# Dense rows of a two-layer graph kernel: their stores and loads issued from ScalarE's queue in the layers

## What was changed

In the layers SP's program has no `bulk_step` any more. ScalarE issues each store behind its norms, after a wait for their completion, and each load a few slots of its program later, after a wait for the store that empties the slot. In the head of a layer (steps 30 and 31; layer 0 has none) the load of step k-1 stands behind the store of step k. The message stage is as it was.

```diff
@@ SP, the layers
             for j in range(2):
-                for k in range(K_H[j], K_M[j] - 1):
-                    bulk_step(k)
                 for n in range(SLOTS_ALL):
                     g, r = n // (R - 1), n % (R - 1) + 1
-                    if r == 2 and K_M[j] + g <= K_E[j]:
-                        bulk_step(K_M[j] + g - 1)
...
-                        if j == 1 and K_M[j] + g == K_E[j]:
-                            sp.wait_ge(b_norm2, BC + 1)
-                            sp.dma_start(out[BC * BR * P:N], slot(BC)[0:BREM, 0, :]).then_inc(bulk_out[BC % SLOTS], 16)
@@ ScalarE
+            def bulk_store(k):
+                b = (k - 1) % SLOTS
+                act.wait_ge(b_norm2, k)
+                act.dma_start(o_bulk[:, (k - 1) * BR:k * BR, :], slot(b)).then_inc(bulk_out[b], 16)
+
+            def bulk_load(k):
+                b, c = (k - 1) % SLOTS, k + SLOTS - 1
+                if c > BC:
+                    return
+                act.wait_ge(bulk_out[b], 16 * ((k - 1) // SLOTS + 1))
+                if c == BC:
+                    act.dma_start(slot(b)[0:BREM, 0, :], x[BC * BR * P:N]).then_inc(bulk_in[b], 16)
+                else:
+                    act.dma_start(slot(b), x_bulk[:, c * BR:(c + 1) * BR, :]).then_inc(bulk_in[b], 16)
...
                 for k in range(K_H[j], K_M[j] - 1):
                     bulk_step(k)
+                    bulk_store(k)
+                    if k > K_H[j]:
+                        bulk_load(k - 1)
...
                 k = K_M[j] - 1
                 if squared(k):
                     bulk_squares(k)
                 bulk_root(k)
+                if k > K_H[j]:
+                    bulk_load(k - 1)
                 rows_T(0)
...
                     if k <= K_E[j] and r == 1:
                         bulk_norm(k - 1, 1, range(BR // 2, BR))
+                    if k <= K_E[j] and r == 2:
+                        bulk_store(k - 1)
+                    if k <= K_E[j] and r == 4:
+                        bulk_load(k - 1)
                     if k < K_E[j] and r == 3 and squared(k):
                         bulk_squares(k)
...
                     if j == 1 and r == 3 and k == K_E[j]:
                         bulk_step(BC + 1, first=False)
+                        act.wait_ge(b_norm2, BC + 1)
+                        act.dma_start(out[BC * BR * P:N], slot(BC)[0:BREM, 0, :]).then_inc(bulk_out[BC % SLOTS], 16)
```

## The program it belongs to

```python
n = layernorm(x + segment_sum((x[src] @ W_node.T + edge_attr @ W_edge.T) @ W_msg.T, dst) / max(deg, 1))
h = n
for l in range(2):
    xw = einsum('nf,rfg->rng', h, W[l])              # 8 relations
    out_j, out_i = xw[edge_type, src], xw[edge_type, dst]
    alpha = segment_softmax(leaky_relu(out_i @ q[l] + out_j @ k[l], 0.2), dst)
    h = relu(segment_sum(alpha * out_j, dst) + bias[l])
out = layernorm(n + h)
```

## Where the time went without the edit

| | before |
|---|---|
| median of 3 runs | 969.32 us (958.32 to 999.42) |
| profiled execution | 959.4 us, its span 957.6 us |
| TensorE matmul busy | 693.4 us, 72% of the span |
| VectorE busy | 752.6 us, 79% |
| ScalarE busy | 566.7 us, 59% |
| GpSimd busy | 593.8 us, 62% |
| DMA queue of SP | 99.35 MB, 32.6% of 16 engines |
| DMA queue of ScalarE | 1.38 MB, 0.6% |
| mean granted TensorE clock | 0.825 |

### Its profile

One profiled execution on the slowest core, in us unless ns is written; L12 is line 12 of the kernel. 1 busy time (PEld: TensorE's weight loads), 2 busy tenths in 40 slices (PEclk: granted clock), 3 DMA queues, 4 the chain that ended last, 5 costly groups with the idle time before them and its releaser, 6 DMA issues.

```text
span 957.6 us, 10662 instructions
## 1 busy us (share of the span) xinstructions
PE 693.4 (72%) x3022; PEld 437.7 (46%) x3022; DVE 752.6 (79%) x1540; ACT 566.7 (59%) x1432; POOL 593.8 (62%) x506
## 2 busy tenths in 40 slices
PE   2646666656666579978999899726999878778840
PEld 2524444544444446544666445423656554434420
DVE  4877878795878887847998999667898878799960
ACT  1516665755566856745798767577777654433531
POOL 6577767676665088888880000048888885877774
PEclk9776675776767669987999799957999999899975
DMA  8374646573644423221653365523232521143210
GB/s 239 124 219 138 183 147 195 167 232 112 211 141 132 141 90 103 96 78 62 218 154 113 97 203 177 173 85 124 70 128 71 191 71 35 50 127 90 76 42 29
DMA packets 87738, 122.97 MB, mean 128 GB/s; under 512 B 14174, under 2 KB 66826, under 8 KB 87679
## 3 DMA queue, kind: packets, MB, share of 16 engines
q1 hardware_dynamic: 69455, 99.35, 32.6%
q0 software_dynamic: 15680, 21.55, 7.8%
q10 hardware_dynamic: 2544, 1.38, 0.6%
HBM read 87.79 MB, written 45.04 MB: 139 GB/s over the span
## 4 chain that ended last, share of the span: by engine, by line
PE 30%; DVE 26%; ACT 14%; issue 14%; POOL 6%; another core or an unknown queue 5%; DMA 3%; SPq 1%; DVEq 0%; POOLq 0%; ACTq 0%
PE ps_y L740 14%; POOL xs L489 5%; DVE work L1386 5%; DVE ys L1201 4%; ACT stage L825 4%; DVE st L1024 4%; DVE opT L1386 3%; PE ps_k L726 3%; PE ps_y L633 3%; PE ps_t L598 2%; ACT xd L853 2%; PE ps_y L634 2%; ACT opT L783 2%; DVE ys L1358 2%
## 5 line engine op out<-in xcount | busy, mean ns | idle before, releaser
L740 PE MATMUL ps_y<-work,wr 128*128 128x512 f32 (+1 forms) x528 | 240.5, 583 | 24.0 <-DVE work L1386 22.2
L489 POOL DMA_INDIRECT xs<-h_table,posI x98 | 131.9, 1346 | 159.9 <-DMA h_table<-ys 130.4
L825 ACT ACTIVATE stage<-stage,nm,rs 128x128 f32<-128x128 f32 x530 | 212.2, 482 | 11.8 <-DVE nm L1020 10.4
L489 POOL DMA_INDIRECT xs<-x_table,posI x98 | 136.8, 1396 | 60.9 <-DMA x_table<-xd 31.3
L1386 DVE SCALAR_TENSOR_TENSOR work<-typB,xs 128x896 f32<-128x896 uint8 x132 | 143.2, 1090 | 28.7 <-PE ps_y L740 17.9
L740 PEld LDWEIGHTS ps_y<-work,wr 128*128 128x128 f32 x528 | 99.7, 202 | 116.7 <-issue 68.3
L550 POOL DMA_INDIRECT out<-xd,outI x98 | 114.7, 1170 | 39.2 <-issue 28.6
L1024 DVE BATCH_NORM_STATS2 st<-stage 128x6 f32<-128x256 f32 x344 | 125.6, 419 | 14.5 <-DMA stage<-in_x 11.4
L489 POOL DMA_INDIRECT xs<-in_x,srcI x98 | 100.6, 1027 | 54.3 <-issue 27.5
L489 POOL DMA_INDIRECT xd<-in_x,dstG x98 | 107.9, 1101 | 38.5 <-issue 29.2
L740 PE MATMUL ps_y<-opT,wr 128*128 128x512 f32 (+1 forms) x256 | 114.1, 565 | 12.9 <-DVE opT L1386 12.6
(11 more groups left out here) (216 smaller groups left out, 1191.0 us busy)
## 6 DMA issues: line engine op xcount, KB each, us to landing
stage<-in_x SPq DMA_DIRECT2D x39, 640.0 KB
out<-stage SPq DMA_DIRECT2D x39, 640.0 KB
xs<-alpha_rows SPq DMA_DIRECT2D x28, 448.0 KB, 3.5
x_table<-xd SPq DMA_DIRECT2D x14, 448.0 KB
h_table<-ys SPq DMA_DIRECT2D x14, 448.0 KB, 3.3
work<-in_src SPq DMA_DIRECT2D x13, 448.0 KB
ys<-in_edge_attr SPq DMA_DIRECT2D x6, 896.0 KB
sameB<-same_rows SPq DMA_DIRECT2D x42, 112.0 KB
```

Source lines behind the costliest of these rows:

```text
L489: nc.gpsimd.indirect_dma_start(out=buf[:, t, :], out_offset=None, in_=table, in_offset=bass.IndirectOffsetOnAxis(ap=idx[:, t:t + 1], axis= ...
L740: mm = pe.matmul(ps_y[:, u, lo:hi], wr[:, r, :], rows, start=(r == 0), stop=(r == R - 1))
L825: ins = a.activation(row, row, ACT.Identity, bias=nm[:, h, n:n + 1], scale=rs[:, h, n:n + 1])
```

## Timing with the edit

Slower: a run takes 0.92% more time than it did.

| | before | after |
|---|---|---|
| median of 42 runs each | 968.22 us (956.79 to 1038.18) | 975.33 us (966.0 to 1052.02) |
| span of the profiled execution | 957.6 us | 970.2 us |
| first product of layer 0 | 348.4 us | 349.4 us |
| last product of layer 0 | 617.3 us | 616.9 us |
| first product of layer 1 | 653.2 us | 661.8 us |

The ratio is 1.0092, with a 95% interval of 1.0071 to 1.0113: 8.9 us slower, 6.9 to 10.9 (the ratio less one, times 968.22). Within 2%, but clear of the scatter.

What follows compares the result with a forecast made beforehand. TensorE, with VectorE close behind, was taken to bound the layers, and a chain through ScalarE the stretch between them. 7.6 + 2 - 2 gave about +8 us, less for scatter: 975 us, 8 in 10 between 961 and 990.

Steps and rivals of the forecast that it cites:

- The main cause: Head of layer 1: chunk 32's load, behind the store of step 31, goes out near 651.1 us instead of 642.53.
- The new wait: Head of layer 1: square root of step 32 near 659.5 us instead of 651.93, 7.6 us of new wait.
- the landing of the load: Head of layer 1: VectorE's statistics could begin 3.8 us after chunk 32's load is issued, near 654.9 us.
- The sum: Whole kernel: 7.6 + 2 - 2, about +8 us on the median, less for its scatter.
- The path: Head of layer 1: all 7.6 us count, as ScalarE's copy, TensorE's first product and the rest follow in order.
- ScalarE's issues: Outside the head: about 48 issues of 0.34 us, 16 us, and short store waits; about 2 us reach the path.
- SP's freedom: SP, freed of waits for norms, may send its spreads earlier, worth 2 us at most.
- the strongest way to the other side: Both layers: spreads VectorE needs, held by SP's norm waits, come free; gain exceeds the head's cost, time 950 us.
- The two guessed terms: Outside the head: about 2 us lost to ScalarE's issues and store waits, at most 2 us gained by earlier SP spreads.

## Looking back

### Why the prediction was right

**The main cause, foreseen.** The prediction said that the load of chunk 32, which SP had issued while ScalarE normalised step 31, would stand behind the store of step 31, and that the head of layer 1 would grow by this. It did. The load went out at 650.88 us instead of 642.53, and TensorE's first product of layer 1 moved from 653.2 to 661.8 us, 8.6 us, against a measured loss of 8.9 us (ratio 1.0092, 1.0071 to 1.0113). In the kernel before, with every store and load on SP and only the loads of the head in this later order, the ratio was 1.0086 (1.0023 to 1.0149, from three runs), and the two square roots of the head were 19.6 us apart instead of 9.6. In the changed kernel with that one load ahead of the norms of step 31, still issued by ScalarE, it was 1.001 (0.9978 to 1.0042).

**The size.** The new wait was put at 7.6 us, from the square root of step 32, forecast for 659.5 us instead of 651.93. It came at 660.31, 8.4 us later than before. The term that was too small is the landing of the load. I took 3.8 us from its issue to the first statistics, as the old order had it; in the new one it took 4.9 (650.88 to 655.77), while the 640 KB store of step 31, which had gone out 0.4 us earlier, may still have been on its way. In the old order a load of the dense rows never met a store of them in flight, as SP waited for the store before it. From the first statistics to the square root it took 4.5 us (655.77 to 660.31), near the 4.6 of the forecast, and not the 5.6 of the kernel before (646.33 to 651.93), where ScalarE's squares stood behind its norms of step 31:

```profile
649.41 1.26 ACT L823 ACTIVATE stage<-stage,rs 128x128 f32<-128x128 f32 x4
...
650.58 0.29 ACT L832 ACTIVATE junk<-stage 128x128 uint8<-128x128 f32 x1
```

So the 8.4 us are 8.35 of the later issue, 1.1 of the longer landing, less 1.1 of squares that no longer wait for norms. The last 0.2 us, to the 8.6 of the first product, are the issue of the next load (0.35 us at 660.34), which ScalarE now gives between the square root and the copy.

**The number.** That the median came out at 975.33 us against a forecast of 975 is luck. The sum was 8 us, and some 2 of them had been taken off as a guess at the scatter of the median before; the medians differ by 7.1 us and the ratio gives 8.9.

**The path.** That all of the wait lies on the path was argued from one copy of ScalarE's, which the first product needs. This is true but half of it. With that copy put ahead of the square root, the first four matmuls came 9.1 us ahead of it, and the kernel was not measurably faster than the changed one (1.0109 against 1.0092; 1.004 to 1.0177, from four runs): VectorE takes the late statistics ahead of its first type mask, and TensorE then waited 7.69 us for the mask. The head has two gates, and the load holds both.

**ScalarE's issues.** About 48 issues of 0.34 us and the waits for stores were put at 2 us on the path. There are 47. With only the head's four issues back on SP and the other 43 left on ScalarE the ratio was 0.998 (0.995 to 1.001), so their cost less SP's gain is 1 us at most. The four issues of the head do cost ScalarE something where the load isn't late: with all 47 on ScalarE and that load early, the head was 2.0 us longer than before (12.9 us from the square root of step 31 to the first product, against 10.8), 1.37 of them a wait of the copy behind a load that waited for a store to land; the ratio of 1.001 (0.9978 to 1.0042) has room for it. Whether the 1.6 us between the first scan of layer 1 and the last belong to ScalarE's issues too is open: that stretch took 164.7 and 164.9 us in the two kernels with everything on SP and 166.1 to 169.2 in the five profiles with ScalarE issuing, at a different granted clock. Layer 0, where 28 of the issues are, took 268.9 us from first to last product before and 267.5 after, but also 264.0 and 271.3 in two other profiles with the same program for it, so it can't show a cost of 1 us. The Trainium skill ("DMA: Bandwidth & Descriptors", Issuing engines are not separate DMA queues) says that issuing from several engines only saves the time of the sequencer that issues. The runs agree as far as they go: ScalarE's queue carried 30.96 MB instead of 1.38, and no kernel with its issues on ScalarE was measurably faster than the one before (0.995 is the lowest end of an interval).

**SP's freedom.** It was put at 2 us of gain at most. No gain can be measured: the same 0.998 holds it and ScalarE's cost together. SP does reach its spreads sooner: its total wait for VectorE's masks, ahead of the spreads of types, rose from 51.9 us (36.9 and 15.0) to 236.0 us (187.0 and 49.0). The waits of SP in the changed kernel (engine, line, what it waited for; total us, times, longest):

```profile
SPq L331 <- DVE work L1405: 187.0, 11, 46.9
...
SPq L331 <- DVE opT L1405: 49.0, 7, 16.0
```

SP merely waits at another instruction, for buffers that VectorE still reads. So the strongest way to the other side, a kernel of 950 us since spreads had been held up, had nothing to stand on: in the kernel before the waits of VectorE's masks ended mostly with TensorE (23.1 us) or with ScalarE's copy (3.6 us), and none with a spread of types. The two guessed terms had the same size and opposite signs, so that they cancelled; their net of zero came out, which was luck in so far as neither was read from a wait, and neither has been measured by itself.

### What to carry to other kernels

When a store and a load are moved from an engine that only waits to one that computes, each takes its place in that engine's order. Write down, for each load, after which work it went out before and after which it does now, and follow it to its first reader; here 43 of 47 issues could move for nothing that could be measured (0.998, 0.995 to 1.001), the four of the head cost 2.0 us in the trace even with their first load early, and that load put late made it 8.6 us. The places to look at are the head and the tail of a loop, where the steps follow one another with no work between them, and a load put "behind the store of the step" comes a whole step late. Before an order on one engine is repaired, look whether a second engine has the same late result in front of its own next work.

### What the runs showed of the hardware

A 640 KB load took 3.8 us from issue to the first use where the store ahead of it had landed (642.53 to 646.33 before, 651.01 to 654.87 with the head on SP, 640.64 to 644.44 with the early load on ScalarE). It took 4.9 us where it went out 0.4 us behind a store of the same size on ScalarE's queue (650.88 to 655.77). In executions with a mean granted clock near 0.80 it was 4.0 us with the store landed (688.39 to 692.37), 6.1 us 0.4 us behind a store on ScalarE's queue (695.10 to 701.21) and 6.3 us likewise on SP's (688.64 to 694.96). So the longer landing goes with the store just ahead and not with the engine that issues; its size varies from 1.1 to 2.3 us in three executions. GpSimd's gathers run beside all of these, so the store's share is argued and not measured by itself. The Trainium skill ("DMA: Bandwidth & Descriptors", Issuing engines are not separate DMA queues) says that transfers started by different engines share the same 16 DMA engines and interleave. No run here has the load and the store on two queues with nothing else changed; for two on one queue the longer landing fits it.

An issue of a 640 KB transfer occupied ScalarE's queue for 0.33 to 0.35 us, as it did SP's, and for 0.44 us where it came right behind another, on ScalarE's (650.88) and on SP's (688.64) alike.
